# A two-layer decoder kernel: the stages before and after its FFN rearranged, the uniform output held apart, x split while it is turned

### What does this kernel compute?

```python
# layer 0
x = ln(x + attn_causal(x))              # "A0": 16 heads, q and k of 3 numbers, v of 16
attn = softmax(clip(q @ k.T * s))       # "X0": 16 heads of 16, 1024 keys
attn = where(any(isnan(attn)), 1/Nkv, attn)   # one nan anywhere: uniform attention everywhere
x = ln(x + (attn @ v) @ Wo + bo)
h = s0 * (concat([x, -x]) @ sign(k0))   # "F": weights are +1 or -1
h = relu(h) * 2
h = relu(s1 * (h @ sign(k1))) * 2       # 1024 x 1024
x = ln(x + s2 * (h @ sign(k2)))
# layer 1
x = ln(x + (x + attn(x) @ Wpost))       # "A1": 16 heads of 64, 4 groups
x = ln(x + xattn(x, ctx))               # "X1": 8 heads of 64, 1024 keys
x = ln(x + shared(x) + top2_of_8_experts(x))  # "M": softplus, square root, top-2 gates
```

### What does the change do?

The uniform output of the nan case is no longer put in ahead of the projection. The mean is multiplied with `Wo` early (`ma`), x plus that product and the bias lies ready in `x_alt` (`GA`, on GpSimd), the true `wo` is added to x before the nans are known, and `GN` picks `x_alt` into x where there is a nan, and takes the statistics then. The turned x of X0 is no longer kept in `xT`: ScalarE writes its high part and VectorE its low part straight from PSUM. s0 and s1 no longer scale the relus: their signs go into x and `k1`, and their sizes into one factor `f_out` at the end, so ScalarE's relu writes the high part and VectorE the low part from PSUM, two passes in place of three. The signs of `k0` are made on VectorE during X0's attention, those of `k1` on ScalarE, those of `k2` on GpSimd. Layer 1's first q, k and v of A1 are listed within the FFN's last product, and the FFN's last LayerNorm within A1's stream. In the experts, batch 0's gates are listed within X1's attention, the hidden products ahead of the gates' use, and the last LayerNorm and the store go by halves. SBUF is laid out by hand, so that the new buffers and the earlier loads find room. Cut to its core:

```diff
+    if kind == "xT" and u[1] == "X0" or kind in ("f0", "f1"):
+        return ("UA", "UD")
     if kind == "xT":
-        return ("UA",) if u[1] in ("in", "A0", "X0") else ("UD",)
+        return ("UA",) if u[1] in ("in", "A0") else ("UD",)
...
-    return u[0] in ("f0", "f1", "f2", "mr", "mh", "mc", "mb", "my")
+    return u[0] in ("f0", "f1", "f2", "mh", "mb", "my") or u[:2] == ("xT", "X0") or u[:3] == ("wo", "X0", 1)
...
-    out = [step("GN", b, after=[last, UD("nf")])] if L == "X0" else []
-    out += [unit("wo", L, b, 0, after=[last]),
-            unit("wo", L, b, 1),
-            step("LS", L, b, after=[UD("wo", L, b, 1)]), step("LP", L, b), step("LN", L, b),
-            unit("xT", L, b, 0), unit("xT", L, b, 1)]
+    if L == "X0":
+        out = [unit("wo", L, b, 0, after=[last, ("GA", (b,))]), unit("wo", L, b, 1),
+               step("GN", b, after=[UD("wo", L, b, 1), UD("nf")])]
+    else:
+        out = [unit("wo", L, b, 0, after=[last]), unit("wo", L, b, 1)]
+    out += [step("LS", L, b, after=[UD("wo", L, b, 1)]), step("LP", L, b), step("LN", L, b),
+            unit("xT", L, b, 0, after=[later(("LN", (L, b)), 1)] if L == "X0" else []), unit("xT", L, b, 1)]
...
-    scored = ("PV", last_one[:4])
-    one = [step("XA", 0, after=[scored, turned_x("X0", 0)]), step("XD", 0), step("FW", 0)]
-    for o in range(FF):
-        one += [unit("f0", 0, o), step("FW", 1 + o), step("FS", 0, 0, o, after=[UA("f0", 0, o)])]
...
+    early = a1_pair(0, 0) + a1_pair(0, 1) + [unit("v", "A1", 0, j) for j in range(2)]
+    early[0] = (*early[0][:2], (UD("xT", "F", 0, 1),))
+    one = [unit("f0", 0, o, after=[UD("xT", "X0", 0, 1)]) for o in range(FF)]
+    one += [unit("f1", 0, o, after=[("UP", ("wo", "X0", 1, 1)), UD("f0", 0, FF - 1), ("FW", (FF - 1,))])
+            for o in range(FF)]
+    one += [unit("f0", 1, o, after=[UD("xT", "X0", 1, 1)]) for o in range(FF)]
     one += [unit("f2", 0, hf) for hf in range(2)]
     for o in range(FF):
-        one += [unit("f1", 1, o), step("FS", 1, 1, o, after=[UA("f1", 1, o)])]
+        one.append(unit("f1", 1, o))
         one += {2: [step("LS", "F", 0), step("LP", "F", 0)], 3: [step("LN", "F", 0)],
-                4: [unit("xT", "F", 0, 0)], 5: [unit("xT", "F", 0, 1)]}.get(o, [])
+                4: [unit("xT", "F", 0, 0)], 5: [unit("xT", "F", 0, 1)] + early[:2], 6: early[2:5], 7: early[5:]}.get(o, [])
     one += [unit("f2", 1, hf) for hf in range(2)]
-    one += [step("LS", "F", 1, after=[UD("f2", 1, 1)]), step("LP", "F", 1), step("LN", "F", 1),
-            unit("xT", "F", 1, 0), unit("xT", "F", 1, 1)]
...
-        [step("NF", after=[("E2", last_one)]), unit("nf")],
+        + [unit("mv", after=[UD("wo", "A0", 1, 1)]), unit("ma")] + [step("GA", b, after=[("BA", ("X0", b))]) for b in range(B)],
+        [step("LD", "signs", after=[UD("wo", "A0", 1, 1)]), 
+         step("K0", after=[("S2", prob_items(("X0", 0, 1))[3])]), step("KS", after=[("S2", prob_items(("X0", 0, 2))[3])])],
+        [step("NF", after=[("E2", last_one)]), unit("nf", after=[later(("NF", ()), 1)])],
+        [step("FW", o, after=[("E2", last_one)]) for o in range(FF)] + [step("K2"), step("LD", "a1", after=[UD("xT", "X0", 1, 1)])],
...
+    drawn = ("AV", (*tiles[-1][:4], 1))
+
+    def gates(b):
+
+        return [step("ZD", b, 0, after=[UD("mr", b)]), step("ZA", b, 0), step("ZD", b, 1), step("ZP", b),
+                step("ZD", b, 2, after=[("ZP", (b,))]), unit("mc", b)]
+
+    def hidden(b):
+
+        return [unit("mh", b, e, after=[drawn, UD("xT", "X1", b, 1)]) for e in range(NE + 1)]
+
+    def mixed(b):
+
+        out = [unit("mb", b, e, after=[UA("mc", b), UA("mh", b, NE)]) for e in range(NE)]
+        out += [unit("my", b, hf) for hf in range(2)]
+        for hf in range(2):
+            out += [step("LS", "M", b, hf, after=[UD("my", b, hf)]), step("LP", "M", b, hf)]
+        return out + [step("LN", "M", b, hf) for hf in range(2)]
...
-        experts(0), experts(1),
+        [unit("mr", 0, at=starts(21), after=[UD("xT", "X1", 0, 1)])] + gates(0),
+        [unit("mr", 1, after=[UD("xT", "X1", 1, 1)])] + gates(1),
+        hidden(0) + mixed(0), hidden(1) + mixed(1),
...
+                wait(sp, "UP", "xT", "X0", 1, 1)
+                for t, n in ((a1_wk, "Wk"), (a1_wv, "Wv")):
                     sp.dma_start(t[:, :, :], rows("L1_attn_" + n)).then_inc(a1_loaded, 16)
...
+                if key == ("A1", 0, 1):
+                    wait(sp, "UP", "f1", 1, FFN // 128 - 1)
...
+                elif kind == "KS":
+                    pool.wait_ge(a1_loaded, 16)
                     nc.gpsimd.tensor_scalar(a1_wq[:, :, :], a1_wq[:, :, :], LAYERS["A1"]["D"] ** -0.5, None, ALU.mult)\
                       .then_inc(a1_scaled, 1)
-                elif kind == "DS" and key == ("A1", 0, 2):
+                elif kind == "K2":
+                    wait(pool, "S2", *last_prob)
+                    nc.gpsimd.tensor_scalar(k2[:, :, :], k2_words[:, :, :].bitcast(U8), 2.0, -1.0, ALU.mult, ALU.add)\
+                      .then_inc(done["K2"], 1)
+                elif kind == "GA":
+
+                    b, = key
+                    wait(pool, "UA", "ma")
+                    wait(pool, "BA", "X0", b)
+                    nc.gpsimd.tensor_tensor(x_alt[:, b * TT:(b + 1) * TT, :], x[:, b * TT:(b + 1) * TT, :],
+                                            alt_out[:, b, :].unsqueeze(1).to_broadcast([128, TT, C]), ALU.add)\
+                      .then_inc(done["GA"], 1)
...
+                elif kind == "FW":
+                    j, = key
+                    act.wait_ge(signs_loaded, 48)
+                    act.wait_ge(f_scaled, 1)
+                    wait(act, "S2", *last_prob)
+                    nc.scalar.activation(k1[:, j, :], k1_words[:, j, :].bitcast(U8), ACT.Identity, bias=f_two[:, 1:2],
+                                         scale=f_two[:, 0:1]).then_inc(done["FW"], 1)
...
+                    elif u[0] == "xT" and u[1] == "X0":
+                        _, L, b, c = u
+                        act.wait_ge(f_scaled, 1)
+                        ins = nc.scalar.activation(xTH[b][:, c, :], bank(u), ACT.Identity, scale=f_sign[:, 0:1])
...
-                        j = int(u[0] == "f1")
-                        act.wait_ge(f_scaled, 2)
-                        m = relu_no[u]
-                        if m >= 2:
-                            wait(act, "FS", *relu_key(relu_units[m - 2]))
-                        ins = nc.scalar.activation(relu[:, m % 2, :], bank(u), ACT.Relu, scale=f_scale[:, j:j + 1])
+                        _, b, o = u
+                        if b:
+                            wait(act, "UP", *(("f1", 0, FFN // 128 - 1) if u[0] == "f0" else ("f2", 0, 1)))
+                        ins = nc.scalar.activation(hH[int(u[0] == "f1")][:, o, :], bank(u), ACT.Relu)
...
+                    link(nc.vector.tensor_tensor(f_up[:, :], f_scale[:, 0:2], f_sign[:, :], ALU.mult))
+                    link(nc.vector.tensor_tensor(f_out[:, :], f_up[:, 0:1], f_up[:, 1:2], ALU.mult))
+                    link(nc.vector.tensor_tensor(f_out[:, :], f_out[:, :], f_scale[:, 2:3], ALU.mult))
+                    nc.vector.tensor_scalar(f_out[:, :], f_out[:, :], 8.0, None, ALU.mult).then_inc(f_scaled, 1)
...
-                    wait(dve, "UA", "rb", "X0", b, 1)
-                    nc.vector.copy_predicated(
-                        outT_n[:, b], x0_nan[:, 1:2].bitcast(I32).unsqueeze(2).to_broadcast([128, 2, T]),
-                        x0_mean[:, b, :].unsqueeze(2).to_broadcast([128, 2, T])).then_inc(done["GN"], 1)
+                    wait(dve, "GA", b)
+                    wait(dve, "UD", "wo", "X0", b, 1)
+                    link(nc.vector.copy_predicated(
+                        x[:, tokens(b, 0):tokens(b, 0) + TT, :].rearrange("p i c -> p (i c)"),
+                        x0_nan[:, 1:2].bitcast(I32).to_broadcast([128, TT * C]),
+                        x_alt[:, tokens(b, 0):tokens(b, 0) + TT, :].rearrange("p i c -> p (i c)")))
+                    statistics(b, 0)
+                    statistics(b, 1).then_inc(done["GN"], 1)
...
+                    elif u[0] == "xT" and u[1] == "X0":
+                        _, L, b, c = u
+                        wait(dve, "UA", *u)
+                        ins = nc.vector.scalar_tensor_tensor(out=xTL[b][:, c, :], in0=bank(u), scalar=f_sign[:, 0:1],
+                                                             in1=xTH[b][:, c, :].bitcast(F32), op0=ALU.mult, op1=ALU.subtract)
+                    elif u[0] in ("f0", "f1"):
+                        _, b, o = u
+                        j = int(u[0] == "f1")
+                        wait(dve, "UA", *u)
+                        ins = nc.vector.scalar_tensor_tensor(out=hL[j][:, o, :], in0=bank(u), scalar=0.0,
+                                                             in1=hH[j][:, o, :].bitcast(F32), op0=ALU.max, op1=ALU.subtract)
                     elif u[0] == "xT":
...
```

(141 more changed lines are left out.)

323 lines of the change are left out of this document (126 added, 197 removed).

### What does the profiler show before the change?

The page is one execution under the profiler, slowest core; times in us unless marked ns, Lnnn a source line. Parts: engine busy times, 40 slices in busy tenths (PEclk is TensorE's granted clock), DMA queues, the critical chain, the costliest instruction groups (busy, mean ns, idle before and its releaser), DMA issues.

```text
span 1313.5 us, 20312 instructions
## 1 busy us (share of the span) xinstructions
PE 1161.1 (88%) x7602; PEld 747.8 (57%) x7602; DVE 736.2 (56%) x1083; ACT 558.7 (43%) x1078; POOL 86.3 (7%) x126
## 2 busy tenths in 40 slices
PE   5999897899898875888699999989999999998886
PEld 2454443223232234777377787767777777786545
DVE  3346466888889846353256655645535555564222
ACT  1344422555555632121166654555424444454130
POOL 0112311000000002000000000000000000000120
PEclk9897768999999987899799999999999999999989
DMA  6010001000000001000433331313453333110000
GB/s 179 9 49 22 4 1 57 1 1 1 0 1 1 1 21 60 1 0 1 111 78 82 74 73 33 89 41 82 95 140 81 81 82 81 45 38 1 1 16 16
DMA packets 46819, 57.44 MB, mean 44 GB/s; under 512 B 12539, under 2 KB 25350, under 8 KB 46726
## 3 DMA queue, kind: packets, MB, share of 16 engines
q1 hardware_dynamic: 42966, 52.48, 16.3%
q10 hardware_dynamic: 3760, 3.67, 0.9%
HBM read 15.23 MB, written 3.15 MB: 14 GB/s over the span
## 4 chain that ended last, share of the span: by engine, by line
PE 76%; DVE 8%; issue 6%; ACT 4%; SPq 2%; DMA 2%; POOL 1%; POOLq 0%; ACTq 0%; DVEq 0%
PE p_unit L1530 19%; PE p_ring L1530 11%; PE p_out L1654 9%; PE p_ring L1550 8%; PE p_ring L1631 8%; PE p_ring L1597 7%; PE p_out L1620 6%; PE p_ring L1575 2%; SPq L885 2%; PE p_unit L1716 2%; PE p_unit L1674 1%; PE p_ring L1589 1%; ACT prob_b L1117 1%; PE p_ring L1568 1%; POOL m_z L1060 1%
## 5 line engine op out<-in xcount | busy, mean ns | idle before, releaser
L1149 ACT ACTIVATE probT_b<-p_ring 128x512 f32<-128x512 f32 x144 | 84.4, 598 | 256.0 <-PE p_ring L1631 255.5
L1343 DVE COPY probT_b<-p_ring 128x512 f32<-128x512 f32 x112 | 77.3, 690 | 185.2 <-PE p_ring L1631 184.8
L1313 DVE TENSOR_REDUCE halves<-p_ring 128x2 f32<-128x1024 f32 x128 | 156.1, 1220 | 44.1 <-PE p_ring L1575 43.9
L1295 DVE TENSOR_REDUCE nmax<-p_ring 128x2 f32<-128x1024 f32 (+1 forms) x128 | 156.1, 1220 | 35.9 <-PE p_ring L1550 35.9
L1131 ACT ACTIVATE prob_a<-p_ring 128x1024 f32<-128x1024 f32 x128 | 130.4, 1022 | 89.7 <-PE p_ring L1597 89.4
L1117 ACT ACTIVATE prob_b<-p_ring,nmax 128x512 f32<-128x512 f32 (+1 forms) x192 | 158.7, 837 | 2.8 <-DVE nmax L1295 2.8
L1550 PE MATMUL p_ring<-stacks 128*128 128x512 f32 x512 | 151.2, 417 | 4.7 <-ACT prob_b L1117 3.8
L1631 PE MATMUL p_ring<-ident,prob_b 128*128 128x128 f32 x1024 | 134.7, 275 | 0.3 <-ACT probT_b L1149 0.3
L1631 PEld LDWEIGHTS p_ring<-ident,prob_b 128*128 128x128 f32 x1024 | 117.7, 142 | 27.7 <-issue 21.0
L1597 PE MATMUL p_ring<-x_q,x_kq 32*128 32x512 f32 x512 | 117.8, 646 | 0.2
L1550 PEld LDWEIGHTS p_ring<-stacks 128*128 128x128 f32 x512 | 87.3, 190 | 20.1 <-ACT prob_b L1117 7.0
(11 more groups left out here) (199 smaller groups left out, 1634.2 us busy)
## 6 DMA issues: line engine op xcount, KB each, us to landing
stacks<-splitH_b SPq DMA_DIRECT2D x144, 128.0 KB, 2.3
stacks<-splitL_b SPq DMA_DIRECT2D x144, 128.0 KB, 2.4
a_st<-a_image SPq DMA_DIRECT2D x64, 32.0 KB, 1.8
ctx_raw<-in_ctx ACTq DMA_DIRECT2D x1, 1536.0 KB, 14.8
x<-in_x ACTq DMA_DIRECT2D x2, 512.0 KB, 5.2
k_words<-in_L_ffn_k SPq DMA_DIRECT2D x1, 1024.0 KB, 6.9
a_wq<-in_L_attn_Wq SPq DMA_DIRECT2D x1, 1024.0 KB, 6.0
a_wo<-in_L_attn_Wpost SPq DMA_DIRECT2D x1, 1024.0 KB, 8.6
```

Source lines behind the costliest of these rows:

```text
L1295: nc.vector.tensor_reduce(nmax[:, n % 4, 0:heads], src, AX.X, ALU.max, negate=True).then_inc(done["M"], 1)
L1313: nc.vector.tensor_reduce(to, src, AX.X, ALU.max, negate=True).then_inc(done["M1"], 1)
```

### What were the times without the change?

| what | value |
| --- | --- |
| median of 3 runs | 1315.32 us (1311.38 to 1319.33) |
| profiled execution, time | 1315.23 us |
| its span | 1313.5 us, 20312 instructions |
| PE busy over the span | 1161.1 us, 88% |
| DVE, ACT, POOL busy | 736.2, 558.7, 86.3 us |
| chain that ended last | PE 76%, DVE 8%, issue 6%, ACT 4% |
| stretch 300 to 400 us (X0 attention) | PE busy 89.76, DVE 84.30, ACT 56.61 us |
| stretch 500 to 530 us | PE busy 13.83, DVE 22.04, ACT 6.71 us, POOL 6.12 us; granted clock 0.66, 0.83, 0.82 |
| stretch 620 to 640 us | PE busy 10.44 us; granted clock 0.77, 0.55 |
| stretch 1000 to 1100 us (X1 attention) | PE busy 96.97, DVE 54.70, ACT 49.33 us |
| ACT over 128x1024 from PSUM, L1131 | 1022 ns mean |

### What did the forecast say?

The prediction took the attentions to be bound by TensorE, with VectorE near it in X0. Its terms, 30 + 20 + 22 - 5 = 67 us saved, led to 1248 us, range 1224 to 1274.

### Did it help?

The kernel now needs 1.4% less time.

The changed kernel takes 1293.65 us (median of 6 runs, 1288.55 to 1303.82), the kernel before 1317.32 us (median of 6, 1307.55 to 1327.06). The ratio is 0.9858, with a 95% interval of 0.9818 to 0.9899: faster by 1.4%, where about 5% had been forecast.

A forecast was written before the change was run, and what follows sets the result against it.

The forecast's parts named there:

- three stretches: Places where TensorE mostly waits for a serial chain: nan count to FFN's second product, FFN to A1, experts; 30, 20, 22 us.
- handover: From the last FFN sum to A1's first scores, 27.4 us: LayerNorm and turns leave the path, 20 us saved.
- X0's end: From X0's last nan count to the FFN's second product: about 25 us instead of 55, 30 us saved.
- the experts: Each batch waits for its gates; making batch 0's earlier and filling batch 1's chain with hidden products saves 22 us.
- the work moved into X0 and X1: k0's signs, GpSimd's scaling and sums in X0's attention, batch 0's gates in X1: 5 us given back.
- work that stays: Between the FFN's last sum and A1's first scores: five projections of 1.97 us each, 10 us not saved.
- gate chain: In the experts: each batch waits some 12 us for its gates, around a 5.44 us power on GpSimd.

### Why the forecast of 1248 us was wrong

**The direction, and the main cause of the gain.** The forecast said that the time lies in serial stretches between attentions, in which TensorE mostly waits, and that shortening them makes the kernel faster. That held in direction, for two of its three stretches. From X0's last exponential to the FFN's second product the trace went from 56.5 to 33.2 us, and from the FFN's last sum to A1's first scores from 27.4 to 1.6 us: 49 us together, the main cause of the gain of 1.4%. For the second of them a run shows it. With the first five products of A1 and the FFN's last LayerNorm listed behind the FFN again, that handover was back at 27.2 us and the kernel took 1307.63 us instead of 1293.65. The saving at X0's end is read from the two traces; of what was moved there, only one batch's projection was put back in a run.

**The size, term by term.** The forecast added up 30 us at X0's end, 20 at the handover and 22 in the experts, less 5 for the work moved into X0 and X1: 67 us. The medians show 24. The term that failed by most is the experts': they gained nothing, as told below. Next is the work moved into X0's attention, then X0's end, with 23 us.

**Work moved into a full stretch was priced too low.** In the traces the attentions took back 27 us where the forecast had 5: 15.9 in X0 and 11.3 in A1 and X1. Of these 11.3 us, 3.4 lie in A1's first head groups and belong to the handover, 5.2 are batch 0's gates in X1, and 2.7 are not put down to anything. In X0:

- GpSimd's scaling of A1's query weights cost X0's attention 7.2 us. It runs 5.40 us over SBUF, and a clip on VectorE that fell into that time took 5.14 us instead of 0.68. With the scaling alone moved behind X0's last turn, the head group went from 42.6 back to 35.4 us and the kernel took 1286.26 us. This is the largest single loss in the attention: the forecast named this operation and k0's signs together, and had 5.75 us on VectorE as the length of the signs, but gave GpSimd's operation no price of its own. The head group in which k0's signs lie took 0.6 us longer; the one with the operation on the idle engine, twelve times that.
- The trace of the kernel before had shown it. There the scaling ran from 498.30 us, and k0's signs on VectorE beside it:

```profile
498.30 5.46 POOL L1051 TENSOR_SCALAR a_wq<-a_wq 128x2048 f32<-128x2048 f32 x1 [6.82 <-DMA a_wo<-in_L_attn_Wpost]
```

```profile
498.40 5.75 DVE L1384 TENSOR_TENSOR k<-k_words 128x2048 fp32r<-128x2048 uint8 x1
```

  In the changed kernel the same instruction, with GpSimd idle, takes 2.28 us:

```profile
271.46 2.28 DVE L1440 TENSOR_TENSOR k<-k_words 128x2048 fp32r<-128x2048 uint8 x1
```

  So 3.5 of the 5.75 us that the forecast took for its length came with the scaling beside it. The Trainium skill, "SBUF — State Buffer", section "SBUF: two separate sides", says that VectorE and GpSimd share one pair of ports as an exclusive lock: between a GpSimd instruction and a VectorE instruction that is in a two-port mode or has two inputs in SBUF, whoever starts first has the pair for the whole instruction, and the other stands still. The clip agrees: it began at 304.82 us and ended 0.5 us after the scaling's end at 309.42. k0's signs agree in part only: they began 0.1 us after the scaling and ended 0.4 us after its end at 503.76, where a full standstill would have left their 2.28 us still to do; here the measurement decides, and they lost 3.5 us and not 5.4. By the same rule the doubled time of the LayerNorm's four passes fits, 3.05 us at 503.47 us where they took 1.39 us elsewhere, since GpSimd's conversion of k2 ran from 503.52 for 1.90 us; no run took that one away.
- The output projection of batch 0, two products of 1.99 us, cost its head group 3.2 us and saved 3.7 us behind the attention. With it alone put back behind the nan count the kernel took 1296.44 us, no difference that the runs show.
- The mean's product, and GpSimd's two sums for the uniform output, stand where X0 begins, and that stretch took 4.8 us more (49.9 against 45.1 us). In five of the six variants' traces, with the same order of work, it took 48.4 to 48.8 us, so a part of over 1 us comes with the execution. Two clips in it, beside GpSimd's sums, took 1.70 and 1.16 us instead of 0.68; one of 2.80 us stands in the kernel before too. No run took these sums away, so how the 4.8 us divide between them and the product of 3.78 us is argued, not shown.

**X0's end to the second product, forecast 30 us less, was 23 us less.** The forecast had the first product start some 12 us after the nan count and run at ScalarE's pace behind the k1 rows, 13 us. It started 15.5 us after the pick, and the k1 rows were done at 510 us, before it. By the trace, what set the end was TensorE's order: the first product's first three units ran by 517.4 us, then batch 1's two turns stood in the queue, 4.3 us of waiting for batch 1's LayerNorm, and the other five units of batch 0 stood behind them. No run changed this order, so it is argued.

**FFN and handover, forecast 20 us less, were about 18 us less.** From the second product through A1's first three head groups the traces have 178.3 us before and 160.3 after. The forecast counted 10 us of projections as work that stays, which they are: with them listed behind the FFN again, the FFN got 11.4 us shorter. The FFN's last LayerNorm and turns did not vanish from the path either, but cost A1's first head groups about 5 us.

**The experts, forecast 22 us less, gained nothing.** The tail got 2.1 us shorter and X1's last stretch 5.2 us longer. The forecast took the length of each gate chain, 12 us twice, for what TensorE loses to it. The waits of the kernel before show 8.3 us for both, as hidden products already ran beside them, in a tail of 117.0 us of which TensorE was busy for 93.1: these 8.3 us are what there was to save in waits for the gates. And it was not saved, for two reasons. Batch 0's gates made X1's last stretch 5 to 7 us longer (45.5 us before, 50.7 in the changed kernel, 52.3 with the same order in other runs). ScalarE's part of it there, first the logarithm, then the next tile's exponential:

```profile
1154.41 1.28 ACT L1209 ACT_TABLE_LOAD   x1
1155.71 0.23 ACT L1209 ACTIVATE m_z<-m_z 128x32 f32<-128x32 f32 x1
1155.95 1.28 ACT L1164 ACT_TABLE_LOAD   x1
```

For 0.23 us of logarithm the attention's ScalarE spends 2.56 us on two table loads, and the chain of waits runs through the second of them. The Trainium skill, "ScalarE: Activation LUTs", section "What ACT_TABLE_LOAD costs", gives about 1283 ns for such a load, and the trace agrees with 1.28 us. The same sentence adds a drain of about 1380 ns for every switch; the trace does not show it, as the first load begins 0.02 us after the activation before it has ended (at 1154.39 us), and the measurement decides. And in the tail, TensorE's unit that turns batch 1's gates was listed ahead of work that was ready, TensorE's own timeline:

```profile
1208.93 10.33 PE L1582 MATMUL p_ring<-xT,m_w 128*128 128x512 f32 x20
1225.99 1.01 PE L1899 MATMUL p_unit<-ident,m_gate 128*9 128x128 f32 x4 [6.73 <-DVE m_gate L1474]
```

With that unit alone listed behind batch 1's hidden products, the tail took 109.4 us instead of 114.9 to 117.1. When batch 0's gates were put back into the tail as well, their turning too behind the hidden products, X1's last stretch got 6.7 us shorter and the tail 6.6 us longer. So in these traces the early gates are worth nothing by themselves, and the order of one unit is worth 5.5 to 7.7 us.

**What stays open.** With the scaling behind X0's last turn, batch 0's gates back in the tail and both batches' gates turned behind their hidden products, the kernel took 1281.36 us, ratio 0.9722. That leaves 33 us to the forecast. By the stretches, about 7 us of them are missing behind X0, 2 us in the FFN and the handover, some 4 us are X0's losses beyond the 5 us allowed for, and 21 us are the experts', whose last stretch of X1 and tail take 161.6 us together with the three moves and took 162.5 us before the change. The changed kernel's profiled execution was also 8.1 us later than before at the end of A0 (217.4 against 209.3 us). Traces of kernels that do the same work up to there have this mark from 200.0 to 218.3 us, so the 8.1 us are not put down to the change.

### What carries over to other kernels?

Price a serial chain by what the bounding engine waits for it in the wait view, not by the chain's length, and price work that moves into a full stretch by its own length on the bounding engine, plus the table loads it brings. An engine that looks idle is no free place: before moving an SBUF pass to GpSimd, look for VectorE instructions in the trace that are longer than their siblings. In an in-order queue, list a unit that ends a long chain behind all work that is ready without it, and then look at the other engines that have a step of the chain: here part of the wait went over to VectorE's queue.

### What did the runs show of the hardware?

The granted clock differs between executions, and with it the time by more than most parts of the change. The changed kernel and the six variants do the same work in the same order up to the end of A0's statistics, yet their profiled executions reached that mark at 200.0, 204.4, 205.8, 211.0, 211.5, 217.4 and 218.3 us. The first 200 us of the one with the late scaling, and then of the changed kernel, in windows (columns as above):

```profile
0.00:200.00 200.00, 165.69 (x990) 87.61 (x990) 105.97 (x175) 70.09 (x105) 35.17 (x77) 0.90 0.16 46
```

```profile
0.00:200.00 200.00, 173.96 (x940) 86.91 (x941) 95.03 (x154) 69.26 (x103) 34.94 (x76) 0.79 0.15 43
```

At 0.90 the core got through 990 matmuls in that time, at 0.79 through 940. The figure is a mean of the clock's two levels, 1.2 and 2.4 GHz. From X0 on it was at the upper one in most stretches, and a head group of X0 with nothing added took 35.4 us in every trace. One stretch stands out: from the last of X0's marks to its last exponential one trace took 80.9 us where the others took 77.6 to 77.8, with a granted clock of 0.79 in parts of it. So in such a kernel stretches between marks mostly compare well in single traces, once their clock has been looked at, and whole times only in medians: effects of 3 to 8 us that the stretches show plainly are within the intervals of four runs.
